# Causal product attention taken four heads at a time, with one entry of the maximum pass per unit and all column sums on TensorE

## The chip, the cores and the metric

The kernel runs on one core of one Trainium2 chip, as one program. Its time is the device time of one execution in microseconds: 2868.46 us is the median of 3 runs (2866.81 to 2870.78). The profile shows one more execution. TensorE is PE in the rows, VectorE is DVE, ScalarE is ACT, GpSimd is POOL, and SyncE (SP) issues most DMAs.

## The reference

Five layers in a row over x of 2 x 2048 tokens x 512, all in fp32: a convolution with blockwise attention (a), a routed expert layer (e1), the attention that the change is in, and the same expert layer again (e2). The attention (16 heads of 32, T = 2048):

```python
def _L0_attn_b_ref(x, Wq, Wk, Wv, Wo):
    ...
    scores = jnp.einsum('bthd,bshd->bhts', q, k)
    mask = jnp.tril(jnp.ones((T, T), dtype=scores.dtype))
    scores = scores * mask
    attn = jax.nn.softmax(scores / T ** 0.5, axis=-1)
    out = jnp.einsum('bhts,bshd->bthd', attn, v).reshape(B, T, H * Dh)
    return out @ Wo
x = x + _L0_ffn_ref(_layernorm(x, axis=-1), L0_ffn_A, L0_ffn_B, L0_ffn_Wr, L0_ffn_br)
x = x + _L0_attn_b_ref(_layernorm(x, axis=-1), L0_attn_b_Wq, L0_attn_b_Wk, L0_attn_b_Wv, L0_attn_b_Wo)
x = x + _L0_ffn_ref(_layernorm(x, axis=-1), L0_ffn_A, L0_ffn_B, L0_ffn_Wr, L0_ffn_br)
```

The mask multiplies: a later key's score is 0, not minus infinity, so later keys still take part in the softmax, each with weight exp(-maximum). The kernel handles them by sums of the later values (`later`) and their number.

## The kernel before

Six stages follow each other with a barrier between: `conv_attention` (suffix _a), `routed_experts` (_e1), `project_qkv` (_p), `causal_product_attention` (_b), `project_context` (_o) and `routed_experts` again (_e2). `project_qkv` writes queries and keys to HBM, each split in a high and a low part (f32r), and values and later sums, a pair of heads (64 floats) at a time. The experts' weights are loaded and split once, in e1, and stay in SBUF for e2.

`causal_product_attention` goes over 16 pairs of heads. A sequence of 2048 queries is cut in 4 chunks of 512 (c). A unit is one key tile of 128 tokens (j) against the queries of one chunk that may see it: 40 units per pair, 28 of them 512 queries wide, four each of 384, 256 and 128, in all 17,408 columns, and the last unit of each chunk is the one of 128. For each unit and each of two heads:

- TensorE computes scores, keys by queries, over 97 rows: high by high, low by high, high by low (3 x 32), and a row that adds minus the query's maximum (L1697). They turn through 3 PSUM banks.
- ScalarE writes their exponentials to SBUF (L1779).
- Three units later TensorE multiplies values, with a column of ones for the sum, by the exponentials: fp32, 33 output rows, head 0 on partitions 0 to 32, head 1 on 64 to 96 of the same bank (L1715). GpSimd first masks the diagonal block (L1631).

The maxima must be there beforehand. While pair g is scored, 80 pieces of pair g+1 are computed in units 0 to 36: TensorE multiplies 128 queries by up to 512 keys over 96 rows (L1663, 3 banks), VectorE takes the maximum of each (L1797, L1799, L1804, L1806). For pair 0 the pieces stand ahead alone, from 1153 to 1206 us. VectorE's maxima are negated, transposed on TensorE, copied by ScalarE and written by a DMA as row 97 of the queries. At a chunk's end ScalarE copies products and sums out (L1764), TensorE transposes them (L1680), and VectorE adds the later part, divides and writes the result (L1833 to L1841), which goes out once per pair.

Each engine's order is written out in its function `at(e, g, u)`; semaphores alone join the engines. `for_pairs` runs pair 0, a loop of 7 times two pairs, and the last pair. The last pair, 2406 to 2464 us, has scores and products but no pieces.

## Time and profile before

| what | us |
|---|---|
| median of 3 runs | 2868.46 |
| profiled execution, its own time | 2865.49 |
| its span, first to last instruction | 2863.8 |
| stage a, to | 517 |
| e1 | 517 to 774 |
| project_qkv | 774 to 1144 |
| causal_product_attention | 1144 to 2474 |
| project_context | 2474 to 2606 |
| e2 | 2606 to 2864 |

TensorE is busy 93% of the span, VectorE 56%, ScalarE 38%, GpSimd 22%. The busy time of matmuls is a union of records, and a record runs from the issue of the first column to the modelled end of the last, so it hides how much work goes on at once. A row of a timeline gives the start, the length, and how many instructions it merges.

### The profile page before, as it was taken

The numbers are of one execution on the slowest core, as the hardware profiler recorded it, in microseconds if no ns is written. First come the engines' busy times: TensorE is split into PE (matmuls) and PEld (weight loads), VectorE is DVE, ScalarE is ACT, GpSimd is POOL, SyncE is SP. The second block draws the span as 40 slices with busy tenths as digits, with TensorE's granted clock in tenths as the row PEclk, the third lists the DMA queues.
The fourth block names the chain that finished last, engine by engine and source line by source line (L and its number), as shares of the span: only waits on it lengthen the run. The fifth ranks groups of instructions, "written<-read, shape, count | busy, mean of one in ns | idle before, by whom it ended". The sixth has DMA issues, their size and how long they took to land. (4 is left out here: it accounts for less than half of the span.)

```text
span 2863.8 us, 41039 instructions
## 1 busy us (share of the span) xinstructions
PE 2655.2 (93%) x12304; PEld 1646.7 (57%) x12304; DVE 1605.8 (56%) x3751; ACT 1091.6 (38%) x2488; POOL 624.5 (22%) x537
## 2 busy tenths in 40 slices
PE   6999998699799998799999999999999999796999
PEld 5777776487577776444444444444444443375787
DVE  4555555567343321767766676767766664133764
ACT  3444544111022121055555555555555456311111
POOL 1334332223034231111111111111111111001321
PEclk9999999899899999599999999999999999898999
DMA  4111210332345554713233333322333320382342
GB/s 116 45 45 44 76 41 30 104 132 88 130 156 165 167 176 147 126 37 59 62 61 61 62 67 67 61 51 47 63 60 62 56 56 8 97 221 98 107 132 74
DMA packets 374713, 247.45 MB, mean 86 GB/s; under 512 B 276016, under 2 KB 282800, under 8 KB 374576
## 3 DMA queue, kind: packets, MB, share of 16 engines
q1 hardware_dynamic: 372400, 237.66, 31.9%
q0 software_dynamic: 2176, 8.39, 0.9%
q14 instruction: 103, 0.84, 0.1%
q8 instruction: 34, 0.56, 0.1%
HBM read 153.47 MB, written 92.27 MB: 86 GB/s over the span
## 5 line engine op out<-in xcount | busy, mean ns | idle before, releaser
L1779 ACT ACTIVATE exps_b<-banks_b 128x512 f32<-128x512 f32 (+3 forms) x1280 | 611.7, 531 | 578.7 <-PE banks_b L1697 564.2
L1797 DVE TENSOR_REDUCE piece_peaks_b<-banks_b 128x1 f32<-128x512 f32 (+3 forms) x1152 | 659.8, 598 | 299.6 <-PE banks_b L1663 292.7
L1715 PE MATMUL banks_b<-exps_b,values_b 128*33 128x512 f32 (+3 forms) x2560 | 598.4, 549 | 0.0
L1663 PE MATMUL banks_b<-keys_b,queries_b 96*128 96x512 f32 (+3 forms) x1280 | 522.5, 436 | 19.7 <-DMA keys_b<-kT 17.8
L1663 PEld LDWEIGHTS banks_b<-keys_b,queries_b 96*128 96x128 f32 x1280 | 241.3, 197 | 424.8 <-DVE piece_peaks_b L1797 223.2
L1631 POOL TENSOR_TENSOR exps_b<-exps_b,since_b 128x256 f32<-128x256 f32 x256 | 186.1, 727 | 1045.6 <-ACT exps_b L1779 1045.3
L1697 PE MATMUL banks_b<-queries_b,keys_b 97*128 97x512 f32 (+3 forms) x1280 | 385.4, 381 | 21.7 <-ACT exps_b L1779 13.5
L1697 PEld LDWEIGHTS banks_b<-queries_b,keys_b 97*128 97x128 f32 x1280 | 236.4, 194 | 90.1 <-ACT exps_b L1779 37.6
L1715 PEld LDWEIGHTS banks_b<-exps_b,values_b 128*33 128x33 f32 x2560 | 96.0, 110 | 188.4 <-issue 164.7
L1003 ACT ACTIVATE xT_high_e<-banks_e 128x512 fp32r<-128x512 f32 x64 | 34.4, 602 | 282.6 <-PE banks_e L197 282.6
L396 POOL TENSOR_TENSOR probs_a<-probs_a,over_sums_a 128x512 f32<-128x512 f32 x64 | 65.9, 1040 | 294.9 <-DVE over_sums_a L722 294.9
L621 ACT ACTIVATE probs_a<-masked_a,minus_peak_a 128x128 f32<-128x128 f32 x256 | 99.0, 393 | 37.5 <-DVE minus_peak_a L717 37.5
L1799 DVE CUSTOM_DVE_ANT_0 scratch_b<-banks_b,upto_b 128x128 f32<-128x128 f32 x384 | 107.3, 279 | 0.0
L1083 DVE TENSOR_TENSOR hidden_e<-banks_e,gate_e 128x512 f32<-128x512 f32 x64 | 43.8, 690 | 112.0 <-PE banks_e L59 112.0
L57 PE MATMUL banks_e<-up_high_e,hiddenT_high_e 128*128 128x512 f32 x256 | 102.1, 399 | 0.2
L57 PE MATMUL banks_e<-down_high_e,xT_high_e 128*128 128x512 f32 x256 | 100.6, 393 | 1.4 <-DVE down_low_e L83 1.4
L58 PE MATMUL banks_e<-down_high_e,xT_low_e 128*128 128x512 f32 x256 | 100.9, 394 | 0.0
L58 PE MATMUL banks_e<-up_high_e,hiddenT_low_e 128*128 128x512 f32 x256 | 100.5, 393 | 0.0
L59 PE MATMUL banks_e<-up_low_e,hiddenT_high_e 128*128 128x512 f32 x256 | 100.1, 391 | 0.0
L59 PE MATMUL banks_e<-down_low_e,xT_high_e 128*128 128x512 f32 x256 | 99.6, 389 | 0.0
L1804 DVE TENSOR_TENSOR scratch_b<-banks_b,upto_b 128x128 f32<-128x128 f32 x128 | 36.3, 283 | 84.1 <-PE banks_b L1663 84.1
L1355 DVE TENSOR_TENSOR queries_low_p<-banks_p,queries_high_p 128x512 fp32r<-128x512 f32 x32 | 22.1, 690 | 108.1 <-ACT queries_high_p L1328 108.1
(251 smaller groups left out, 4342.3 us busy)
## 6 DMA issues: line engine op xcount, KB each, us to landing
queries_b<-qT SPq DMA_DIRECT2D x192, 128.0 KB, 3.0
keys_b<-kT SPq DMA_DIRECT2D x192, 128.0 KB, 3.1
x_e<-x SPq DMA_DIRECT2D x16, 1024.0 KB, 6.0
result_e<-x SPq DMA_DIRECT2D x16, 1024.0 KB, 5.5
x_a<-x SPq DMA_DIRECT2D x8, 1024.0 KB, 7.5
result_a<-x SPq DMA_DIRECT2D x8, 1024.0 KB, 5.4
x<-result_a SPq DMA_DIRECT2D x8, 1024.0 KB, 4.3
x<-result_e SPq DMA_DIRECT2D x8, 1024.0 KB, 7.4
```

The source lines that it names most:

```text
L57: pe.matmul(out, stationary.high[at], moving.high[mv], start=first, stop=False)
L58: pe.matmul(out, stationary.low[at], moving.high[mv], start=False, stop=False)
L59: return pe.matmul(out, stationary.high[at], moving.low[mv], start=False, stop=last)
L396: pool.tensor_tensor(probs[e][h][:], probs[e][h][:], over_sums[e][h][:].rearrange("p (t a) -> p t a", a=1).broadcast_to([P, TT, P]), ALU.mult,
L621: done = act.activation(probs[e][h][:, t, :], masked[h][:, t, :], ACT.Exp, bias=minus_peak[e][h][:, t : t + 1], scale=A_SCALE, accum_out=s ...
L1631: pool.tensor_tensor(corner, corner, since[:].rearrange("p (a q) -> p a q", a=1).broadcast_to([P, 2, P]), ALU.mult).then_inc(diagonal_mask ...
L1663: pe.matmul(banks[:, piece_bank(n), 0:width], queries[e][0:ROWS, h, tile(i)], keys[e][0:ROWS, h, CHUNK * k : CHUNK * k + width], start=Tru ...
L1697: pe.matmul(banks[:, score_bank(u, h), 0:width], keys[e][0 : ROWS + 1, h, tile(j)], queries[e][0 : ROWS + 1, h, q0 : q0 + width], start=Tr ...
L1715: last = pe.matmul(banks[64 * h : 64 * h + WITH_SUM, PRODUCTS + c % 2, CHUNK - width :], values[e][:, j, h, :], exps[u % KEPT][:, h, 0:wid ...
L1779: act.activation(exps[u % KEPT][:, h, 0:width], banks[:, score_bank(u, h), 0:width], ACT.Exp, scale=B_SCALE).then_inc(exp_done[h], 1)
L1797: last = dve.tensor_reduce(piece_peaks[:, h, i, k : k + 1], banks[:, piece_bank(n), 0:before], AX.X, ALU.max)
L1799: last = dve.tensor_tensor_reduce(scratch[n % (RING + 1)][:], banks[:, piece_bank(n), before : before + P], upto[:], 1.0, -BIG, ALU.mult, ...
```

## The change

Attention goes over 8 quads of four heads. Scores keep their form, but turn through two PSUM banks (4 and 5): score n waits until everything up to use n-2 of these banks is drained, in one counting of scores, transposed maxima and transposed results. The products have 32 output rows, one 32-partition strip of bank 6 per head, and a second set of four matmuls with a stationary matrix of ones makes each head's column sums in the same strips of bank 7. The lag between scores and products is 2 units.

The maximum pass uses the high parts alone, 32 rows per head, four heads on four strips of rows into banks 0 to 3. It has 36 entries a quad: 24 whole ones (128 queries by 512 keys, four heads), and three per chunk for the diagonal. Each of the 36 units that don't end a chunk has one entry, and entries run half a quad ahead. An entry waits until VectorE has taken the one before, from all four banks at once. Entries 0 to 17 of quad 0 run ahead alone.

At a chunk's end ScalarE copies products and sums (512 columns each), TensorE transposes both, ScalarE copies both results, VectorE normalises four tiles of 128 columns, and each chunk is stored. Queries and keys have one buffer, by chunk; maxima are made, transposed and written by chunk. The loop is three times two quads. `SHARED` is empty, so GpSimd adds nothing.

Outside this function: values, later sums and context lie by token (512 floats a row), which makes one DMA of four; and the experts' weights are loaded and split again in e2.

```diff
--- before.py
+++ after.py
@@ routed_experts, load of the weights @@
-            if load_experts:
-                for dst, src in experts.constants:
-                    sp.dma_start(dst, src).then_inc(experts.constants_loaded, 16)
-                for n in range(3):
-                    experts.weights.load(sp, n)
+            for dst, src in experts.constants:
+                sp.dma_start(dst, src).then_inc(experts.constants_loaded, 16)
+            for n in range(3):
...
@@ project_qkv, load and store by token @@
-                    for t in from_last:
-                        store_by_pair(v, values, t, values_stored)
+                    store_by_token(v, values, values_stored)
                     sp.wait_ge(bank_drained, start + K0 + KT)
                     store_split(kT, keys, keys_stored)
...
@@ causal_product_attention @@
+        entries = []
+        for c in range(QC):
+            entries += [("whole", TT * c + t, k) for t in range(TT) for k in range(c)]
+            entries += [("diagonal", c, c), ("third", c, c), ("second_and_fourth", c, c)]
+        ENTRIES = len(entries)
+        last_entry = [entries.index(("second_and_fourth", c, c)) for c in range(QC)]
+        LAG = 2
         KEPT = 5
...
+        SHARED = {0: (), 1: (), 2: (), 3: ()}
...
-        PIECE_BANKS, SCORE_BANKS, PRODUCTS = (0, 1, 2), (3, 4, 5), 6
...
+        PAIR_BANKS, OUT_BANK, SUM_BANK = (4, 5), 6, 7
...
+            def entry(e, g, ahead, n):
...
+                wait_for(pe, entry_taken, ENTRIES * q + n)
...
+                for at, i, j, tiles in blocks:
+                    for h in range(QUAD):
+                        rows = slice(B_DIM * h, B_DIM * (h + 1))
+                        last = pe.matmul(
+                            banks[:, h, P * at : P * (at + tiles)], queries_high[rows, tile(i)],
+                            keys_high[eq][rows, P * j : P * (j + tiles)], start=True, stop=True,
+                        )
+                last.then_inc(entry_filled, 1)
+
+            def take_bank(g, phase, use):
+
+                n = number(g, phase, use)
+                wait_for(pe, bank_drained, n - 1)
+                return pair_bank(phase, use)
...
-                for h in range(2):
+                    wait_for(pe, copied, 2 * (QC * g + c) - 1)
+                width = width_of(u)
+                for h in range(QUAD):
+                    rows = slice(B_DIM * h, B_DIM * (h + 1))
                     last = pe.matmul(
-                        banks[64 * h : 64 * h + WITH_SUM, PRODUCTS + c % 2, CHUNK - width :], values[e][:, j, h, :],
-                        exps[u % KEPT][:, h, 0:width], start=j == 0, stop=j == TT * c + TT - 1,
+                        banks[rows, OUT_BANK, CHUNK - width :], values[e][:, j, rows], exps[u % KEPT][:, h, 0:width],
+                        start=j == 0, stop=j == TT * c + TT - 1,
                     )
                 last.then_inc(products_done, 1)
...
+            def add_columns(g, c, what, width, first, last):
+
...
+                for h in range(QUAD):
+                    done = pe.matmul(
+                        banks[B_DIM * h : B_DIM * (h + 1), SUM_BANK, CHUNK - width :], ones[:], what[:, h, 0:width],
+                        start=first, stop=last,
+                    )
...
+            def at(e, g, u, phase):
...
+                if scored(phase):
+                    scores(g, u, phase, (0, 1))
+                if due:
+                    entry(e, g, ahead, n)
+                elif up is not None:
+                    products(ep, gp, up, phase, back)
+                if scored(phase):
+                    scores(g, u, phase, (2, 3))
+                if due and up is not None:
+                    products(ep, gp, up, phase, back)
+                if up is not None:
+                    sums(gp, up)
+                for c in turns_at(u, phase):
+                    turn_peaks(g, phase, c)
+                for c in ends_at(u, phase, LAG + 1):
+                    turn_sums(g, phase, int(u < LAG + 1), c)
...
+            def exponentials(g, u, phase, heads):
...
+                for h in heads:
+                    bank = filled(g, phase, ("scores", u, h))
+                    width = width_of(u)
+                    act.activation(exps[u % KEPT][:, h, 0:width], bank[:, 0:width], ACT.Exp, scale=B_SCALE).then_inc(
+                        bank_drained, 1
+                    )
...
+            def take_entry(g, n):
+                kind, a, k = entries[n]
+                dve.wait_ge(entry_filled, ENTRIES * g + n + 1)
+                four = banks[:, 0:QUAD, :]
+                if kind == "whole":
+                    dve.tensor_reduce(piece_peaks[:, :, a, 3 + k], four, AX.X, ALU.max).then_inc(entry_taken, 1)
...
```

The change puts another sequence on TensorE. In these rows a name with a line is one matmul instruction or a run of equal ones (x4), the last figure is outputs by columns streamed, and `REGISTER_ALU` computes a value to wait for. L1663 are pieces of the maximum pass, L1697 scores, L1715 products. Before, in the body of the loop over pairs, the products of one unit, two pieces and the two scores of another:

```order
L1715 MATMUL banks_b<-exps_b,values_b 33x256 x2
L1661 REGISTER_ALU
L1663 MATMUL banks_b<-keys_b,queries_b 128x512
L1661 REGISTER_ALU
L1663 MATMUL banks_b<-keys_b,queries_b 128x512
L1697 MATMUL banks_b<-queries_b,keys_b 128x512
L1696 REGISTER_ALU
L1697 MATMUL banks_b<-queries_b,keys_b 128x512
```

After, one unit of full width in the body of the loop over quads (L1835 is an entry of the maximum pass, L1871 scores, L1890 products, L1901 the column sums):

```order
L98 REGISTER_ALU
L1871 MATMUL banks_b<-queries_b,keys_b 128x512
L98 REGISTER_ALU
L1871 MATMUL banks_b<-queries_b,keys_b 128x512
L98 REGISTER_ALU
L1835 MATMUL banks_b<-keys_high_b,queries_high_b 128x512 x4
L98 REGISTER_ALU
L1871 MATMUL banks_b<-queries_b,keys_b 128x512
L98 REGISTER_ALU
L1871 MATMUL banks_b<-queries_b,keys_b 128x512
L1890 MATMUL banks_b<-exps_b,values_b 32x512 x4
L1901 MATMUL banks_b<-exps_b,ones_b 32x512 x4
```

One unit now has four scores in two twos with an entry between them, then four products and four column sums of 32 output rows each; before it had two scores, one or two pieces, and two products of 33 output rows.

The second place is ScalarE around the end of a chunk. Before (L1779 exponentials, L1764 the copy of products and sums out of PSUM):

```order
L1779 ACTIVATE exps_b<-banks_b 128x384 x2
L1779 ACTIVATE exps_b<-banks_b 128x256 x2
L1779 ACTIVATE exps_b<-banks_b 128x128 x2
L1779 ACTIVATE exps_b<-banks_b 128x512 x6
L1764 ACTIVATE sumsT_b<-banks_b 33x512 x2
L1779 ACTIVATE exps_b<-banks_b 128x512 x12
```

After (L1989 exponentials, L1995 and L1999 the copies of the products and of the sums, L1963 and L1965 the copies of both once they are transposed, L1972 the weights of the later tokens, L1957 the copy of the transposed maxima):

```order
L1972 ACTIVATE later_weight_b<-minus_peaks_b 128x16
L1989 ACTIVATE exps_b<-banks_b 128x512 x4
L1957 ACTIVATE minus_peaks_T_b<-banks_b 16x128
L1989 ACTIVATE exps_b<-banks_b 128x512 x4
L1995 ACTIVATE outT_b<-banks_b 128x512
L1999 ACTIVATE sumsT_b<-banks_b 128x512
L1989 ACTIVATE exps_b<-banks_b 128x512 x4
L1963 ACTIVATE turned_out_b<-banks_b 128x512
L1965 ACTIVATE turned_sums_b<-banks_b 128x16
```

A chunk's end had two copies of 33 rows for two heads; it now has two copies of 128 rows for four heads, and two more copies one unit later.

## Rows read from the trace of the kernel before

**Rows 1.** The page: busy us, share of the span, instructions of each engine.

```profile
PE 2655.2 (93%) x12304; PEld 1646.7 (57%) x12304; DVE 1605.8 (56%) x3751; ACT 1091.6 (38%) x2488; POOL 624.5 (22%) x537
```

**Rows 2.** Windows by stage: length, busy us of five engines, PEclk, DMA, GB/s.

```profile
1153.00:1206.00 53.00, 45.17 (x82) 23.20 (x82) 46.91 (x140) 0.39 (x2) 1.99 (x1) 0.50 0.66 119
...
1206.00:2406.00 1200.00, 1172.50 (x5054) 518.68 (x5054) 814.93 (x2245) 641.43 (x1351) 203.41 (x256) 0.98 0.30 57
...
2406.00:2464.00 58.00, 57.20 (x238) 18.82 (x236) 4.24 (x12) 40.29 (x84) 10.34 (x15) 1.00 0.05 10
...
2474.00:2606.00 132.00, 107.49 (x512) 88.96 (x512) 44.83 (x65) 18.97 (x33) 0.00 (x0) 0.93 0.74 198
...
517.00:774.00 257.00, 229.60 (x1120) 183.76 (x1120) 156.02 (x279) 43.30 (x83) 59.65 (x32) 0.95 0.32 107
...
2606.00:2864.00 258.00, 230.29 (x1120) 183.59 (x1120) 151.51 (x276) 39.56 (x80) 59.68 (x32) 0.94 0.30 99
```

**Rows 3.** Who waited for whom, 1206 to 2400 us: total us, times, longest.

```profile
ACT exps_b L1779 <- PE banks_b L1697: 543.1, 530, 5.2
```

**Rows 4.** Groups by form, 1206 to 2400 us: busy us, mean ns, idle before.

```profile
L1715 PE MATMUL banks_b<-exps_b,values_b 128*33 128x512 f32 x1672 | 446.4, 612 | 0.0
...
L1715 PE MATMUL banks_b<-exps_b,values_b 128*33 128x128 f32 x236 | 25.3, 294 | 0.0
...
L1779 ACT ACTIVATE exps_b<-banks_b 128x512 f32<-128x512 f32 x840 | 455.8, 594 | 412.8 <-PE banks_b L1697 399.4 <-issue 12.3
...
L1779 ACT ACTIVATE exps_b<-banks_b 128x128 f32<-128x128 f32 x118 | 26.4, 275 | 33.0 <-PE banks_b L1697 32.5
...
L1797 DVE TENSOR_REDUCE piece_peaks_b<-banks_b 128x1 f32<-128x512 f32 x720 | 480.9, 687 | 207.0 <-PE banks_b L1663 202.4
...
L1797 DVE TENSOR_REDUCE piece_peaks_b<-banks_b 128x1 f32<-128x128 f32 x120 | 34.5, 288 | 45.9 <-PE banks_b L1663 45.9
...
L1804 DVE TENSOR_TENSOR scratch_b<-banks_b,upto_b 128x128 f32<-128x128 f32 x119 | 33.7, 283 | 58.3 <-PE banks_b L1663 58.3
...
L1815 DVE TENSOR_SCALAR minus_peaks_b<-peaks_b 128x32 fp32r<-128x32 f32 x15 | 10.0, 669 | 0.5
```

**Rows 5.** Timeline, one unit of the last pair: start us, length us, engine, operation.

```profile
2430.44 0.73 PE L1697 MATMUL banks_b<-queries_b,keys_b 97*128 97x512 f32 x2
...
2431.03 1.09 ACT L1779 ACTIVATE exps_b<-banks_b 128x512 f32<-128x512 f32 x2 [0.56 <-PE banks_b L1697]
...
2431.10 1.05 PE L1715 MATMUL banks_b<-exps_b,values_b 128*33 128x512 f32 x4
2432.08 0.30 PEld L1697 LDWEIGHTS banks_b<-queries_b,keys_b 97*128 97x128 f32 x2 [0.84 <-issue]
```

**Rows 6.** Timeline, a unit with a piece in the middle pairs.

```profile
1894.62 0.63 PE L1697 MATMUL banks_b<-queries_b,keys_b 97*128 97x512 f32 x2
...
1895.05 1.08 ACT L1779 ACTIVATE exps_b<-banks_b 128x512 f32<-128x512 f32 x2 [0.34 <-PE banks_b L1697]
...
1895.09 0.40 PE L1663 MATMUL banks_b<-keys_b,queries_b 96*128 96x512 f32 x1
...
1895.42 1.05 PE L1715 MATMUL banks_b<-exps_b,values_b 128*33 128x512 f32 x4
```

**Rows 7.** Timeline, the last pair: an exponential and the weight load behind it.

```profile
2408.24 0.45 ACT L1779 ACTIVATE exps_b<-banks_b 128x128 f32<-128x128 f32 x2
...
2408.57 0.19 PEld L1697 LDWEIGHTS banks_b<-queries_b,keys_b 97*128 97x128 f32 x1 [0.22 <-ACT exps_b L1779]
```

**Rows 8.** Timeline, one plain fp32 product of 128x128x512 in project_qkv.

```profile
961.18 1.03 PE L1318 MATMUL banks_p<-values_p,after_p 128*128 128x512 f32 x2
```

**Rows 9.** Windows of line L479 alone: two 64-row tiles, 16 matmuls of 128 columns.

```profile
301.17:301.72 0.55, 0.55 (x5) 0.55 (x5) 1.00 1.08 417
301.72:302.16 0.44, 0.44 (x9) 0.44 (x8) 1.00 0.90 340
```

**Rows 10.** Waits in project_context, 2474 to 2606 us.

```profile
PEld banks_o L197 <- DVE Wo_low_o L83: 5.2, 1, 5.2
```

864 lines of the change are left out of this document (499 added, 365 removed).

## The prediction

> **What bounds the kernel now.** I read the page first, then the windows by stage, the waits and the forms of the attention, and last single units in the timeline. TensorE is busy 93% of the span [rows 1], and in the attention's middle 1172.5 of 1200 us at a granted clock of 0.98 [rows 2]. ScalarE waits 543 us for scores there [rows 3], so TensorE's order sets the pace. Only the pieces of pair 0 (53 us, clock 0.50) and the last pair (58 us) look different [rows 2]. So the change is worth what it does to TensorE's cycle in the attention, 1330 us from 1144 to 2474.
>
> What a cycle consists of. Two heads' products at 512 columns are four records that merge to 1.05 us [rows 5, 6]. The groups confirm it: 446.4 us over 418 such groups is 1.07, and 25.3 over 59 at 128 columns 0.43 [rows 4]. The slope is 1.66 ns a column, four passes at 2.4 GHz, and 0.2 us is the tail. One plain fp32 product of 512 columns takes 1.03 us as well [rows 8]: the two heads, in different strips of output rows, run beside each other for the price of one. A score's record is 0.40 us [rows 4], of which 0.21 is streaming; two in a row start 0.23 apart [rows 6]. Going into the products costs 0.12 (they start 0.33 after the matmul before [rows 6], 0.21 of it streaming). Leaving them costs 0.20: the next weight load is issued 0.98 after they start, 0.13 beyond their 0.85 [rows 5], and 0.10 of load is exposed (the merged pair of scores is 0.73 there against 0.63 [rows 5, 6]), less the 0.025 that the products lost in the same way.
>
> Check: a pair before streams 14.5 us of scores, 14.5 of pieces (17,408 x 2 columns each) and 29.0 of products; 40 x 0.32 of switches, 3.5 of pitch and some 4.5 at chunk ends make 78.8. Fifteen of these and 57.5 are 1240 against 1258 measured [rows 2]; the missing 18 are loop boundaries and the first 20 us at half clock.
>
> **The change part by part.** *The unit.* Only two banks carry scores, so score 2 waits for exponential 0 and score 3 for exponential 1. Handovers: 0.04 from score to exponential (a first score over at 1894.62 + 0.40, ScalarE starting at 1895.05 [rows 6]), 0.05 back (the first of two exponentials of 0.275, from 2408.24, is over at 2408.52, the load behind it starts at 2408.57 [rows 4, 7]), then 0.10 of load. Two exponentials take 1.09, so they start 0.49 apart and last 0.59 [rows 5]. For 512 columns from the first score's stream: exponential 0 at 0.44, exponential 1 at 0.93, both over at 1.03 and 1.52; score 2 at 1.18, score 3 at 1.67, products at 1.67 + 0.21 + 0.14 = 2.02, products and column sums until 3.73 if four strips run beside each other, 0.20 out: 3.93 us a unit. Without products and sums that is 2.22 us; with the exponentials' lengths scaled between those of 512 and 128 columns [rows 4] it is 1.91 at 384 and 1.74 at 256 (there the entry, not the exponential, holds score 2), and 1.00 in the 128 column unit, which has no entry and so does the products between its scores. A quad: 28 x 2.22 + 4 x (1.91 + 1.74 + 1.00) = 80.8.
>
> *Products and sums.* 8 x 17,408 columns at 2.4 GHz: 58.0 us a quad. Two column strips side by side are shown [rows 5, 8], four are not. Bounds: 58.0 if four fit, 116.0 if only two do. I take 58.0, as the row has no loss from one strip to two.
>
> *The entry* stands where score 2 waits anyway. In, it ends at 0.65 + 0.21 = 0.86 us if four strips of rows run at once, 1.5 if one after the other. Two 64-row strips do run at once: line L479 starts 5 matmuls in 0.55 us while one strip works, 9 in 0.44 when both do [rows 9]. Hidden in the first case, 0.3 us a unit in the second. I take hidden. VectorE: 687 ns for 512 columns and 288 for 128 [rows 4] give 1.04 ns an element and 0.155 fixed, so 2.29 us for 2048, below the 3.9 us of a unit. A diagonal takes two such passes, 4.6, and the third entry, then 0.7 + 1.8 and the final maximum (0.35 and 0.67 [rows 4]); three units have room for it, except at unit 2, where the units are short: 1.2 us a quad. VectorE's own sum is near 100 us a quad, so it does not bind.
>
> *Chunk ends.* Two copies of 512 columns as long as exponentials delay the next exponential by 0.5 us; the eight transposes cost 0.11 each (0.55 / 5 [rows 9]), and the next score waits for the copy of the first result, another 0.5: 1.87 us, four times 7.5. The bound below is 0.9 a chunk (the transposes alone), 3.7 a quad; above, 2.5. The maxima's transposes and copies: 0.8. GpSimd's masks are a unit and more ahead of their products; the peak row of chunk 3 is written at unit 21 and wanted at 24. Their cover is 3 units, 9 us.
>
> A quad: 80.8 + 58.0 + 7.5 + 0.8 + 1.2 = 148.3; eight 1186. Four loop boundaries instead of eight and the same slow start: 16. The last quad has no entries in its second half, and products between the scores save 0.64 in some 20 units: -13. Together 1189.
>
> *The pass ahead.* 18 entries alone: VectorE 12 x 2.29 + 9.3 x 2 = 46, fills at half clock 0.9 each where nothing covers them, 18 of them, 16: 62 us against 53 [rows 2]. Its first loads are two of 256 KB (queries and keys, high parts of one chunk) where six of 128 KB stood, so I let it start at 1149, four us earlier than 1153 [rows 2]. Scores begin at 1212 instead of 1206. The tail grows from 10 to 12.
>
> *Other stages.* The experts' weights reloaded: e1 with loading takes 257 us, e2 without 258 [rows 2], so 0, and at most 3. Context in rows of 2 KB instead of 256 B: TensorE waits 5.2 us for the weights behind those loads [rows 10]; I take 5, and 1 at the end of project_qkv.
>
> **Sum.** The attention ends at 1212 + 1189 + 12 = 2413 instead of 2474: -61, with the others -67. The profiled execution, 2865.5 us, becomes 2798.5; the median of the runs lies 3 us above that execution: 2801, said as 2800.
>
> **Rivals.** *1, slower: four strips of columns don't run four abreast.* All rests on L1890 and L1901. The gain of 67 us over 320 units is 0.21 us a unit, of 1.71; above that the change loses. Two abreast costs 58 us x 8 = 464: 3264. Three abreast at first and the fourth after, half of that: 3030. For it: four streams of 128 fp32 rows at once are nowhere in the trace. Against it: the second strip costs nothing.
> The Trainium skill, TensorE: Matmul & The Clock Gate, Measured speedup vs the span model, has three column tiles at 2.38 times one, not 3. By that factor products and sums would grow by a quarter of 58 us a quad, some 120 us in all, and the kernel would come to an estimated 2920. At two strips the trace disagrees (1.05 against 1.03 us), and three or four no run here shows.
> *2, same or slower: the entry's four matmuls run one after the other.* Then score 2 starts at 1.72, 0.3 us a unit later, 10 us a quad: 2880. Against it L479 [rows 9], though with half as many strips.
> *3, faster: chunk ends and boundaries hide.* Transposes fall into waits: 60 us less, 2740. Against it: before, the same copies showed in the 4.5 us a pair.
> *4: the clock.* TensorE waits more in the new cycle. If the granted clock fell to half, 0.50 as in the pass ahead [rows 2], 58.0 + 40 us a quad more make 3550. Against it: the last pair streams 1.28 of 1.64 us [rows 5] at 1.00 [rows 2], the new unit 2.8 of 3.93.
>
> **Chances.** Forecast 0.66 (own range 2750 to 2855), rival 1 0.13, rival 2 0.08, rival 3 0.10, rival 4 0.03. The range 2725 to 2900 leaves out rivals 1 and 4 and a little of the rest. About 0.2% (6 us) is what a measurement tells from no change. Faster: 0.75; within: 0.04 (edges of the forecast and rival 2); slower: 0.21.
>
> **What would show it.** Right: a full unit of 3.9 us, groups of 8 records of products in 1.05 us, score 3's load waiting for ScalarE in every unit; L1835's four records starting together; VectorE's pass of 2048 near 2.29 us; attention from 1144 to about 2413; e2 as long as before. Wrong: 8 records merging to 1.5 us or more (rival 1); 0.85 us of entry (rival 2); no wait of TensorE on ScalarE; PEclk below 0.9; TensorE waiting on VectorE's entries in full units.

## The result

The changed kernel takes 2855.48 us (median of 6 runs, 2848.73 to 2859.08), the one before 2871.74 us (6 runs, 2866.81 to 2874.88). The ratio is 0.9943, with a 95% interval of 0.993 to 0.9957: 16 us faster, where 67 were forecast. The direction was right and the time lies inside the range, but the gain is a quarter of the forecast. What failed is the part of the sum that the prediction gave to the first seven units of a quad and to the turns of the loop; the part for full units held.

### The profile page after: what moved, and what is told of

It is laid out like the page before. It is cut to its first block and busy times, and to the rows that moved or that the text cites. A ratio compares the mean times of both kernels' runs of the same rounds, so it can differ in the third digit from the quotient of the medians.

```text
span 2849.6 us, 42259 instructions
## 1 busy us (share of the span) xinstructions
PE 2570.5 (90%) x15264; PEld 1537.8 (54%) x15264; DVE 1505.8 (53%) x1898; ACT 1090.0 (38%) x2523; POOL 610.5 (21%) x452
## 5 line engine op out<-in xcount | busy, mean ns | idle before, releaser
L1989 ACT ACTIVATE exps_b<-banks_b 128x512 f32<-128x512 f32 (+3 forms) x1280 | 616.8, 532 | 448.3 <-PE banks_b L1871 427.5
L2027 DVE TENSOR_REDUCE piece_peaks_b<-banks_b 128x4 f32<-128x2048 f32 x192 | 440.3, 2293 | 333.0 <-PE banks_b L1835 332.5
L1871 PE MATMUL banks_b<-queries_b,keys_b 97*128 97x512 f32 (+3 forms) x1280 | 507.6, 452 | 48.0 <-ACT exps_b L1989 21.5
L1871 PEld LDWEIGHTS banks_b<-queries_b,keys_b 97*128 97x128 f32 x1280 | 219.8, 193 | 419.7 <-ACT exps_b L1989 221.8
L1778 POOL TENSOR_TENSOR exps_b<-exps_b,since_b 128x512 f32<-128x512 f32 x128 | 163.8, 1280 | 1098.0 <-ACT exps_b L1989 1098.0
L1890 PE MATMUL banks_b<-exps_b,values_b 128*32 128x512 f32 (+3 forms) x2560 | 311.5, 560 | 0.3 <-POOL exps_b L1778 0.2
L1901 PE MATMUL banks_b<-exps_b,ones_b 128*32 128x512 f32 (+3 forms) x2560 | 304.1, 548 | 0.0
L1835 PE MATMUL banks_b<-keys_high_b,queries_high_b 32*128 32x512 f32 (+3 forms) x1664 | 159.3, 424 | 76.0 <-DVE piece_peaks_b L2027 31.2
L1835 PEld LDWEIGHTS banks_b<-keys_high_b,queries_high_b 32*128 32x128 f32 x1664 | 74.6, 196 | 172.8 <-issue 87.8
L1901 PEld LDWEIGHTS banks_b<-exps_b,ones_b 128*32 128x32 f32 x2560 | 80.3, 114 | 145.9 <-issue 139.1
L2029 DVE TENSOR_TENSOR scratch_b<-banks_b,upto_b 128x2048 f32<-128x2048 f32 x32 | 73.3, 2292 | 94.6 <-PE banks_b L1835 94.0
L57 PE MATMUL banks_e<-up_high_we,hiddenT_high_e 128*128 128x512 f32 x256 | 101.8, 397 | 0.2
L59 PE MATMUL banks_e<-down_low_we,xT_high_e 128*128 128x512 f32 x256 | 100.8, 394 | 0.0
L59 PE MATMUL banks_e<-up_low_we,hiddenT_high_e 128*128 128x512 f32 x256 | 100.8, 394 | 0.0
L58 PE MATMUL banks_e<-down_high_we,xT_low_e 128*128 128x512 f32 x256 | 100.3, 392 | 0.0
L1890 PEld LDWEIGHTS banks_b<-exps_b,values_b 128*32 128x32 f32 x2560 | 51.3, 109 | 74.6 <-issue 67.8
```

What stands on the lines that cost most here:

```text
L57: pe.matmul(out, stationary.high[at], moving.high[mv], start=first, stop=False)
L58: pe.matmul(out, stationary.low[at], moving.high[mv], start=False, stop=False)
L59: return pe.matmul(out, stationary.high[at], moving.low[mv], start=False, stop=last)
L1778: pool.tensor_tensor(corner, corner, since[:].rearrange("p (a q) -> p a q", a=1).broadcast_to([P, QUAD, P]), ALU.mult).then_inc(diagonal_m ...
L1835: last = pe.matmul(banks[:, h, P * at : P * (at + tiles)], queries_high[rows, tile(i)], keys_high[eq][rows, P * j : P * (j + tiles)], star ...
L1871: pe.matmul(out[:, 0 : CHUNK - q0], keys[0 : ROWS + 1, j // TT, h, tile(j % TT)], queries[0 : ROWS + 1, c, h, q0:], start=True, stop=True, ...
```

## The profile after

The page of the changed kernel, the span and the rows that answer to [rows 1] and to the clock:

```profile
span 2849.6 us, 42259 instructions
...
PE 2570.5 (90%) x15264; PEld 1537.8 (54%) x15264; DVE 1505.8 (53%) x1898; ACT 1090.0 (38%) x2523; POOL 610.5 (21%) x452
...
PEclk9999999799989999589999989999899999898999
```

TensorE is busy 85 us less than in [rows 1], but the span is only 14.2 us shorter. The difference is idle time. Some of the work was also done at a lower clock, which adds to the busy time. Windows of the changed kernel (length, busy us of the five engines, granted clock, DMA share, GB/s): all scoring; units 0 to 6 of quad 4; the rest of quad 4; units 0 to 6 of quad 5, which open a turn of the loop.

```profile
1207.80:2452.40 1244.60, 1175.17 (x8201) 444.01 (x8198) 718.43 (x515) 675.23 (x1463) 201.65 (x191) 0.96 0.28 66
1839.50:1869.70 30.20, 26.01 (x199) 11.41 (x197) 17.01 (x14) 16.24 (x38) 8.09 (x9) 0.89 0.57 136
1869.70:1996.70 127.00, 120.12 (x847) 44.09 (x845) 78.25 (x54) 68.53 (x146) 17.78 (x16) 1.00 0.29 66
1997.30:2033.90 36.60, 29.33 (x198) 13.07 (x197) 17.01 (x14) 16.40 (x38) 7.57 (x8) 0.72 0.42 101
```

The first row is the step that missed: scoring lasts 1244.6 us, not 1189. The third row shows where it did not: over the 33 units from 7 on, the clock is 1.00 and TensorE is busy 95%. The second and fourth rows show the place. The first seven units of a quad take 30.2 us, 36.6 behind a turn of the loop; the clock is 0.89 and 0.72 there, a mix of its levels 2.4 and 1.2 GHz.

A full unit in the timeline (start, length, engine, operation) came out as forecast:

```profile
1959.61 2.28 ACT L1989 ACTIVATE exps_b<-banks_b 128x512 f32<-128x512 f32 x4 [1.68 <-PE banks_b L1871]
...
1960.26 0.19 PEld L1871 LDWEIGHTS banks_b<-queries_b,keys_b 97*128 97x128 f32 x1 [0.33 <-ACT exps_b L1989]
1960.26 0.99 PE L1871 MATMUL banks_b<-queries_b,keys_b 97*128 97x512 f32 x2
...
1961.18 1.06 PE L1890 MATMUL banks_b<-exps_b,values_b 128*32 128x512 f32 x8
...
1962.06 1.04 PE L1901 MATMUL banks_b<-exps_b,ones_b 128*32 128x512 f32 x8
...
1963.57 2.28 ACT L1989 ACTIVATE exps_b<-banks_b 128x512 f32<-128x512 f32 x4 [1.68 <-PE banks_b L1871]
```

From one row of exponentials to the next is 3.96 us (3.93 forecast). Eight records of products merge to 1.06 us, no longer than the four of [rows 5].

The exponentials' starts, unit by unit, give the rest. Us from the first exponential of one unit to that of the next, units 0 to 6; the forecast line follows from the prediction's own terms (score parts, products, 1.87 for the chunk ends in units 2 and 6, 1.2 for VectorE in unit 2):

| | 0 | 1 | 2 | 3 | 4 | 5 | 6 | sum |
|---|---|---|---|---|---|---|---|---|
| forecast | 3.1 | 2.3 | 6.5 | 2.3 | 3.1 | 2.65 | 5.8 | 25.75 |
| after, quad 4 | 3.0 | 2.8 | 7.0 | 4.3 | 4.4 | 3.4 | 5.3 | 30.2 |
| after, quad 5 (behind a turn of the loop) | 9.8 | 2.8 | 4.6 | 4.3 | 3.6 | 4.4 | 7.0 | 36.6 |

Unit 3, with 128 columns and no entry, takes 4.2 to 4.3 us in every quad but should take 2.3. The timeline of quad 4 says why, once one knows what GpSimd has in its queue. L1778 is the mask of a diagonal unit, L1768 the later part of a chunk:

```profile
1846.19 0.56 PE L1835 MATMUL banks_b<-keys_high_b,queries_high_b 32*128 32x128 f32 x8 [1.22 <-DVE piece_peaks_b L2038]
...
1847.13 1.94 PE L1890 MATMUL banks_b<-exps_b,values_b 128*32 128x512 f32 x8
...
1848.84 1.83 PE L1901 MATMUL banks_b<-exps_b,ones_b 128*32 128x512 f32 x8
...
1853.98 1.28 POOL L1778 TENSOR_TENSOR exps_b<-exps_b,since_b 128x512 f32<-128x512 f32 x1 [4.87 <-ACT exps_b L1989]
...
1855.40 1.07 POOL L1768 TENSOR_TENSOR later_part_b<-later_values_b,later_weight_b 128x512 f32<-128x512 f32 x1
...
1856.51 0.21 ACT L1972 ACTIVATE later_weight_b<-minus_peaks_b 128x16 f32<-128x16 f32 x1 [2.60 <-POOL later_part_b L1768]
...
1857.30 1.28 PE L1871 MATMUL banks_b<-queries_b,keys_b 97*128 97x512 f32 x2 [1.88 <-ACT exps_b L1989]
```

Two things stand here. The first three rows: TensorE waits 1.22 us for VectorE (1.2 was forecast), and the products and sums behind it take 1.94 and 1.83 us, not 1.06 and 1.04, as the clock is at 1.2 GHz. The window of these 3.4 us, and of 3.4 us behind the second wait, show it (the clock is the figure behind the busy times, 0.50):

```profile
1847.00:1850.40 3.40, 3.40 (x18) 0.59 (x16) 2.58 (x4) 0.66 (x2) 1.27 (x1) 0.50 0.81 209
1857.30:1860.70 3.40, 3.40 (x20) 1.48 (x20) 0.47 (x1) 1.52 (x3) 0.76 (x1) 0.50 0.00 0
```

The last four rows: at chunk 1's start ScalarE's later_weight waits for GpSimd's later_part of chunk 0. GpSimd makes this part in `weigh_later`, at the chunk's fourth unit and behind the mask of that unit, which itself waits for the unit's exponentials. ScalarE stands 2.60 us with the exponentials of unit 4 queued behind, TensorE 1.88 us for its third score, and its clock falls a second time. The waits of later_weight from 1212 to 2400 us:

```profile
ACT later_weight_b L1972 <- POOL later_part_b L1768: 20.8, 8, 2.6
```

The turn of the loop, before unit 0 of quad 3. "Issue" is time in which TensorE waited for nothing that the profile shows:

```profile
1678.78 1.22 PE L1871 MATMUL banks_b<-queries_b,keys_b 97*128 97x512 f32 x2 [4.12 <-issue]
...
1679.93 0.69 PE L1835 MATMUL banks_b<-keys_high_b,queries_high_b 32*128 32x128 f32 x7
1685.31 0.70 PE L1835 MATMUL banks_b<-keys_high_b,queries_high_b 32*128 32x128 f32 x9 [4.69 <-issue]
```

TensorE stops twice, the second time in the middle of an entry's 16 records, where nothing can be waited for. A turn costs 11.7 us: quads 1 to 6 take 943.2 us, and six like quad 6 (153.3) would take 919.8; the two turns share 23.4. The kernel before lost 5.6 at each of six turns, if its shortest middle pair (77.5 us) is a pair without a turn: pairs 1 to 14 take 1118.5 us where 14 times 77.5 would be 1085. That is 33.5 in all, an upper bound, as some pairs without a turn are longer too.

## The experiments

All are the changed kernel with the edits shown. Ratios are against the kernel before, on the same chip, with 95% intervals. "Unit" times are those of the first exponentials, as above.

**One edit each.** The first moves GpSimd's work.

```diff
-                if is_diagonal(u):
-                    mask_diagonal(g, u, phase)
...
                 for c in range(QC):
-                    if u == first_unit[c] + 3:
+                    if u == first_unit[c]:
                         weigh_later(g, c)
+                if is_diagonal(u):
+                    mask_diagonal(g, u, phase)
```

> One edit to the changed kernel: GpSimd calls weigh_later at a chunk's first unit, ahead of that unit's mask, and no longer behind the mask of the chunk's fourth unit. In the changed kernel ScalarE's later_weight at chunk 1's start waits 2.6 us for GpSimd's later_part of chunk 0 (20.8 us in 8 waits in all), which is still queued behind the four masks. Theory A (this wait delays exp 0 of unit 4, TensorE then waits for the exps, and its granted clock falls behind that): the waits of later_weight go to about 0, each quad of four heads loses 1 to 4 us, 10 to 30 us in all, and the second dip of the clock in a quad goes or shrinks. Rival B (the first unit's time is set by something else, or GpSimd's mask of unit 0, now 1.3 us later, becomes the wait): 0 to 5 us in all, and a wait for the mask shows on TensorE.

Measured: 2822.16 us, ratio 0.9834 (0.9814 to 0.9854), 31 us of 2871 below the changed kernel by the ratios, 28 by the profiles. Quad 6, units 0 to 6, and behind it the two rows of GpSimd and ScalarE at chunk 1's start:

```profile
2137.80:2164.80 27.00, 24.75 (x198) 11.37 (x197) 17.01 (x14) 16.19 (x38) 7.99 (x9) 0.94 0.63 151
...
2138.41 1.07 POOL L1768 TENSOR_TENSOR later_part_b<-later_values_b,later_weight_b 128x512 f32<-128x512 f32 x1
...
2144.44 0.56 PE L1835 MATMUL banks_b<-keys_high_b,queries_high_b 32*128 32x128 f32 x8 [1.22 <-DVE piece_peaks_b L2038]
...
2151.96 0.22 ACT L1972 ACTIVATE later_weight_b<-minus_peaks_b 128x16 f32<-128x16 f32 x1
```

27.0 us where the same units of the changed kernel's quads 4 and 6 took 30.2. Unit 3 takes 2.5 us in all eight quads instead of 4.3; later_weight stands without a wait, the part that it waits for is made 12 us ahead of it; the second dip of the clock (a fall to 1.2 GHz for a few us) is gone. No mask is late. Theory A holds, at the top of its range.

**The loop written out.**

```diff
-            with engine.Fori(0, (QUADS - 2) // 2) as r:
+            for r in range((QUADS - 2) // 2):
```

> One edit to the changed kernel: the hardware loop over the six middle quads is written out, so that no engine branches. In the changed kernel the two seams between its iterations take 11.5 us each beyond a seam without a branch (unit 39 7.0 instead of 2.5 us, unit 0 10.1 instead of 3.0). Theory A (the branch and the refill of the instruction streams cost it): both seams fall to a plain quad boundary, attention 20 to 23 us shorter. Rival B (fetching costs the same in straight code, spread out): under 5 us shorter, and small waits of kind issue appear all over. Rival C (longer code costs elsewhere: the stage starts later or streams stall more): slower.

Measured: 2847.42 us, ratio 0.9919 (0.9902 to 0.9935), 7 us less; by the profile scoring is 2.7 us shorter (1241.9). Two of its quads, which now look alike:

```profile
1368.30:1525.00 156.70, 148.95 (x1045) 56.68 (x1044) 95.26 (x68) 84.69 (x184) 25.31 (x25) 0.96 0.32 75
1525.00:1682.20 157.20, 149.17 (x1045) 56.68 (x1044) 95.26 (x68) 84.68 (x184) 25.38 (x25) 0.96 0.32 75
```

The turns are gone as A says, but each quad of the middle costs 157 us, not 153.3: units 7 to 23 take 63.2 instead of 62.1, units 24 to 38 59.4 instead of 58.4, and quad 0 of the changed kernel, which was never in the loop, shows these longer times too. A's mechanism holds and B's number: the turns went, but little was gained. B's mechanism is not seen, as the scores' waits of kind issue are no more than before (162.3 us against 161.6 from 1212 to 2400 us). Of the nearly 4 us that a quad costs more, 2.1 are these longer units; the rest lies in units 0 to 6 (31.8 us in place of 30.2), where the clock is low for 13.7 us at a stretch and not twice for 3.4. Why units 7 to 38 run nearly 2% slower written out was not settled.

The Trainium skill, Runtime: NRT & Kernel Launch, Instruction fetch mechanics, says that fetching runs ahead only in sequence and that a taken branch whose target is not in the two pages held must wait for its page. The two stops of 4.12 and 4.69 us agree with this, and so does their absence here, where no wait of kind issue on TensorE is above 1.7 us. The section gives this as one reason why kernels prefer full unrolling; here it brought 7 us of the 23.

**The maximum pass one entry later.**

```diff
-        AHEAD = ENTRIES // 2
+        AHEAD = ENTRIES // 2 - 1
```

> One edit to the changed kernel: the maximum pass runs 17 entries ahead and not 18, so that the three entries of a chunk's diagonal fall on units 1, 2 and 4 and not on 0, 1 and 2. In the changed kernel the entry of unit 2 waits 1.2 us for VectorE, TensorE is idle, and its granted clock is 1.2 GHz for the next 3.4 us, in which unit 2 takes 7.0 us instead of 4.6. Theory A (the idle time brings the dip): units 1 to 3 lose 1.2 us of wait and up to 2.4 us of dip in every quad, and the pass ahead of scoring is one entry (2.7 us) shorter: 10 to 30 us in all. Rival B (the dip follows from the narrow units themselves, whose matmuls are few, wherever the entries stand): only the wait and the entry go, 5 to 12 us, and the dips stay. Rival C (peaks of chunk 3 come too late for its first score): up to 3 us lost per quad, slower.

Measured: 2844.67 us, ratio 0.9908 (0.989 to 0.9926), 10 us less, though its profiled run, at 2853.4 us, was its slowest. Unit 2 takes 4.6 us in quads 1, 2, 4 and 6, so the dip is gone there; but unit 6 takes 7.6 to 8.2 us in quads 1 to 6, where it took 5.3 in the even ones, with the clock down behind the wait for later_part. In quads 3 and 5, behind a turn, unit 2 became longer (4.6 to 7.0 and 6.8). One stall was shortened and the dip moved to the next one. Neither A nor B alone describes it; C is out.

**Part of the column sums added up on GpSimd first.** The kernel before did not do this; its sums came with the products, from a column of ones. The second line goes with the first: it says for which add the buffer of a chunk's first shared unit must be kept.

```diff
-        SHARED = {0: (), 1: (), 2: (), 3: ()}
+        SHARED = {0: (), 1: (), 2: (0, 2, 4, 6), 3: (0, 2, 4, 6, 8, 10)}
...
-                        held_by = before + 1 if opens_sharing(before) else before
+                        held_by = before + 2 if opens_sharing(before) else before
```

> One part of the change undone in part: in chunks 2 and 3 the exps of units 0, 2, 4, 6 (and 8, 10) are added up by GpSimd into one tile, which TensorE then sums over the rows once. TensorE loses 10 sums of 128x512 and gains 2 in each quad, 8 x 0.86 us = 6.9 us. Theory A (TensorE is the bound in the full units, and GpSimd's adds, some 5 us for 128x2048 at the 1.28 us that a mask of 128x512 took, fit between): a full unit without its sum takes 3.1 us, attention 45 to 55 us shorter. Rival B (ScalarE's exps and their order set the unit's time, so that only part of a missing sum comes back): 3.4 to 3.7 us, 15 to 30 us shorter. Rival C (GpSimd is late: an add takes over 7 us, exps tiles are held and ScalarE waits for share_added, or VectorE's maxima slow down beside it): no gain or slower.

Measured: 2822.16 us, ratio 0.9828 (0.9811 to 0.9844), 33 us less; by the profile scoring is 24 us shorter. A full unit without its sum takes 3.1 us, as A says, but some units grew, unit 32 up to 6.8 us, so the gain is that of rival B. Around one of them (the rows of DVE and POOL that matter):

```profile
1945.54 4.56 POOL L1796 TENSOR_TENSOR shared_b<-shared_b,exps_b 128x2048 f32<-128x2048 f32 x1 [2.41 <-ACT exps_b L1989]
1946.53 3.61 DVE L2051 TENSOR_SCALAR minus_peaks_b<-peaks_b 128x16 fp32r<-128x16 f32 x1
...
1952.39 0.50 PE L1835 MATMUL banks_b<-keys_high_b,queries_high_b 32*128 32x512 f32 x4 [2.03 <-DVE piece_peaks_b L2027]
```

Sixteen elements a partition take VectorE 3.61 us, elsewhere 0.17. It ends at 1950.14, GpSimd's add at 1950.10: an operation on VectorE stood still until GpSimd's was over, and TensorE waited 2.03 us for the entry behind it. That is the last part of rival C.

**Combinations.** The first two edits of order together: weigh_later moved, and 17 entries ahead.

> Two edits to the changed kernel: GpSimd's weigh_later at a chunk's first unit, and the maximum pass 17 entries ahead in place of 18. With the first alone, unit 2 of the six middle quads still takes 6.4 to 7.3 us, with TensorE at 1.2 GHz for 3.4 us of it, and 5.3 us in the last quad, where no dip falls; with the second alone, unit 2 took 4.6 us in even quads and the dip stood at units 5 and 6 instead. Theory A (a dip follows a stretch in which TensorE stood idle, and these two waits are the idle stretches of a quad): with both gone no dip is left in a quad away from the loop's seams, unit 2 takes 4.6 us, units 0 to 6 about 24 to 25 us in place of 27.1, and attention is 15 to 20 us shorter than with the first edit alone. Rival B (the dip follows from the narrow units themselves): a dip of 1.5 to 2.5 us stays somewhere in units 1 to 6, and 3 to 8 us come back.

Measured: 2808.21 us, ratio 0.9782 (0.9766 to 0.9798), 15 us below weigh_later moved alone; by the profile 18. All scoring, and units 0 to 6 of quad 6:

```profile
1205.40:2408.30 1202.90, 1158.97 (x8205) 441.08 (x8202) 720.78 (x516) 674.96 (x1463) 200.12 (x189) 0.98 0.29 68
2122.30:2146.90 24.60, 23.18 (x198) 10.87 (x197) 17.01 (x14) 16.20 (x39) 7.98 (x9) 1.00 0.79 169
```

24.6 us at a clock of 1.00, three quads so (1, 4 and 6); in quad 2 unit 2 still takes 6.2, with a dip. By its size theory A holds, but its cause does not cover all: the second edit shortens TensorE's wait before the entry from 1.22 us to 0.69 and does not remove it, and this wait is the same, 0.68 to 0.69, in quad 2 and in the three quads without a dip. With these two lines moved the kernel stands at -63 us, where the forecast of the change was -67. That is near by chance in part: the second line also takes away half of the 9.6 us of waits for VectorE that the forecast had counted, and scoring begins 4 us earlier.

The same move of weigh_later with the loop written out:

> Two edits to the changed kernel: GpSimd's weigh_later at a chunk's first unit, and the loop over the six middle quads written out. Written out alone, the loop gave back its two seams (23 us) but each of the six quads became about 1.1 us longer in units 7 to 23, 1.0 in units 24 to 38 and up to 1.6 in units 0 to 6, so that 3 us of it were left. Theory A (the costs add up): 3 to 8 us shorter than with weigh_later moved alone. Rival B (part of what the written-out quads lost was only where the dips of the clock fell): 10 to 18 us shorter than with weigh_later moved alone.

Measured: 2806.15 us, ratio 0.9775 (0.9759 to 0.9792), 17 us below weigh_later moved alone: Rival B. Unit 2 takes 5.0 to 5.3 us in quads 2, 4 and 5 and 6.9 in 1, 3 and 6, though TensorE waits 1.05 us before the entry in quads 2 and 4 as in 1, 3 and 6. So a wait of equal length may be followed by a dip or not, and costs found one at a time did not add up.

Then idle time as the cause of the dip by itself, on the kernel with weigh_later moved: work that is thrown away, put ahead of the place where TensorE waits for VectorE.

```diff
                     out = take_bank(g, phase, ("scores", u, h))
+                    for _ in range(4 if u == 2 and h == 1 else 0):
+                        pe.matmul(
...
+                        )
                     pe.matmul(
```

> The kernel with weigh_later moved alone (maximum pass 18 entries ahead again), and in every unit 2 four more matmuls of the second head's scores into the same bank ahead of the one that counts: work whose result is overwritten, so that TensorE is busy in the 1.2 us in which it otherwise waits for VectorE before the entry (four times some 0.2 us). Theory A (the granted clock falls behind the stretch in which TensorE idles): the idle time before the entry goes from 1.2 to about 0.4 us, no dip follows it away from the loop's seams, and unit 2 takes 5.3 us in place of 6.9, so that 5 to 12 us come back although there is more work. Rival B (the dip comes from the narrow matmuls of units 0 to 2 or falls by itself there): unit 2 stays at 6.9 us or becomes longer, 0 to 8 us slower.

Measured: 2813.11 us, ratio 0.9792 (0.9774 to 0.981), 12 us by the ratios below the same kernel without the added work, but 7 by the profiles, of which unit 2 accounts for 5 (three quads of 1.6). The timeline of quad 6 (the added lines shift later line numbers by 6; L1896 are the products):

```profile
2138.68 0.56 PE L1835 MATMUL banks_b<-keys_high_b,queries_high_b 32*128 32x128 f32 x8 [0.75 <-DVE piece_peaks_b L2044]
...
2139.60 1.06 PE L1896 MATMUL banks_b<-exps_b,values_b 128*32 128x512 f32 x8
```

In the same place without it TensorE had waited 1.22 us, and the eight records took longer:

```profile
2145.35 1.32 PE L1890 MATMUL banks_b<-exps_b,values_b 128*32 128x512 f32 x8
2146.43 1.95 PE L1901 MATMUL banks_b<-exps_b,ones_b 128*32 128x512 f32 x8
```

More work, less time: unit 2 takes 5.3 us in quads 1, 2 and 6, as A says, though 6.9 in quad 4 still, behind the same wait of 0.74 us. That less idle time makes a dip rarer fits this; that it is the whole cause does not.

Sharing sums once more, on top of the two edits:

> Three edits to the changed kernel: weigh_later at a chunk's first unit, the maximum pass 17 entries ahead, and every second full unit of chunks 2 and 3 summed by GpSimd into one tile. Sharing alone took the full units that lose their sum from 3.96 to 3.1 us (54 us in all by 8 x 8 such units less what the flushes cost), but attention got only 24 us shorter, as unit 32 and 33 took up to 6.8 us, unit 2 8.1, and the clock fell more often. Theory A (the lost part is VectorE's minus_peaks, which waits for the end of GpSimd's add: 3.61 us instead of 0.17, and so delays the next entry and TensorE): the same operation still takes up to 4 us here, and the kernel is 15 to 25 us faster than without the third edit. Rival B (GpSimd is simply late with the masks): TensorE's products wait for the mask, and the gain is below 15 us.

Measured: 2742.74 us, ratio 0.9556 (0.954 to 0.9572), 65 us below the two edits, and not the 15 to 25 that theory A took over from the run of sharing alone. Quad 6 of it, and all scoring:

```profile
2066.20:2206.90 140.70, 137.12 (x981) 53.26 (x980) 95.65 (x68) 84.67 (x184) 61.92 (x33) 1.00 0.31 72
...
1203.30:2340.20 1136.90, 1097.03 (x7685) 422.62 (x7682) 726.64 (x516) 675.18 (x1463) 492.32 (x253) 0.99 0.30 72
```

Eight sums fewer are 6.8 us a quad (147.5 to 140.7, in quads without a dip), some 54 in all; the other 11 are dips and turns that became shorter. The maxima now fall one entry later, and the tensor_scalar that took 3.61 us takes at most 0.52, so it no longer holds TensorE up: theory A was wrong that this operation would still take up to 4 us.

> The kernel of three edits (weigh_later at a chunk's first unit, 17 entries ahead, shared sums) with a fourth: VectorE writes the negated maxima straight out of the last tensor_reduce, so that the tensor_scalar between two tiles, which waited for GpSimd's add (3.61 us instead of 0.17), is gone. Theory A (the tensor_scalar that waits for GpSimd costs what sharing did not give): no unit of 6.8 us at units 31 to 33, fewer dips, 8 to 20 us faster than with three edits. Rival B (tensor_reduce is held up by GpSimd as well, or the delay of VectorE was covered): within 4 us of it.

```diff
-                dve.tensor_scalar(
-                    minus_peaks[:, c, :], peaks[:].rearrange("p h t -> p (h t)"), -1.0, None, ALU.mult
-                ).then_inc(peaks_negated, 1)
+                dve.tensor_reduce(
+                    minus_peaks[:, c, :].rearrange("p (h t) -> p h t", t=TT),
+                    piece_peaks[:, :, TT * c : TT * c + TT, :], AX.X, ALU.max, negate=True,
+                ).then_inc(peaks_negated, 1)
```

Measured: 2746.73 us, ratio 0.9566 (0.955 to 0.9582), no difference: Rival B in its second form, the delay was gone already.

Two of three units shared, (0, 1, 3, 4, 6) and (0, 1, 3, 4, 6, 7, 9, 10):

> The kernel of four edits (weigh_later moved, 17 entries ahead, shared sums, negated maxima), with two of three full units shared and not every second: units 0, 1, 3, 4, 6 of chunk 2 and 0, 1, 3, 4, 6, 7, 9, 10 of chunk 3. TensorE loses three more sums of 0.86 us in a quad, 20 us in all; GpSimd's adds take 4.56 us each, 9.1 us for two in three units that would last 10.2 us. Theory A (GpSimd keeps up): 15 to 21 us faster than with every second unit. Rival B (GpSimd comes late with adds or the masks behind them, so that ScalarE waits for an exps tile or TensorE for a mask): under 10 us faster, or slower, with waits for GpSimd on ScalarE or TensorE. Rival C (a unit without its sum is bound by VectorE's entry of 2.29 us and its handover, so that two in a row take more than 3.1 us each): 5 to 15 us faster.

Measured: 2897.09 us, ratio 1.0093 (1.0076 to 1.0109), 150 us slower than with every second. None of the three: ScalarE doesn't wait for GpSimd and TensorE for no mask, and two shared units in a row take 3.1 us each. But units 17 and 29 take 12 us:

```profile
1969.36 4.14 DVE L2060 TENSOR_TENSOR denominator_b<-turned_sums_b,later_count_b 128x16 f32<-128x16 f32 x1
...
1973.54 4.91 POOL L1796 TENSOR_TENSOR shared_b<-shared_b,exps_b 128x2048 f32<-128x2048 f32 x1
...
1974.39 4.61 DVE L2067 TENSOR_TENSOR out_b<-numerator_b,over_sum_b 128x512 f32<-128x512 f32 x1
1978.93 2.28 DVE L2027 TENSOR_REDUCE piece_peaks_b<-banks_b 128x4 f32<-128x2048 f32 x1
1981.26 1.12 PE L1835 MATMUL banks_b<-keys_high_b,queries_high_b 32*128 32x128 f32 x16 [7.53 <-DVE piece_peaks_b L2027]
```

Two operations of the normalise, each with both inputs in SBUF, stand still beside two adds in a row: the first takes 4.14 us instead of 0.17, the last 4.61 instead of 0.69. The entry's reduction behind them starts some 8 us later, and TensorE waits 7.53 us. If so, the places of the adds matter and not their number. The last run keeps the number. It also has the second line of the earlier sharing edits (`before + 2`), which the run just shown did not need as its first two shared units follow each other:

```diff
-        SHARED = {0: (), 1: (), 2: (), 3: ()}
+        SHARED = {0: (), 1: (), 2: (0, 2, 4, 5, 7), 3: (0, 2, 4, 5, 7, 8, 10, 11)}
```

> The kernel of four edits (weigh_later moved, 17 entries ahead, shared sums, negated maxima), with as many units shared in chunk 3 as in the pattern that became slower (eight, and five in chunk 2), but not the ones around a normalise: units 0, 2, 4, 5, 7 of chunk 2 and 0, 2, 4, 5, 7, 8, 10, 11 of chunk 3. In the slower pattern GpSimd added at unit 28 as VectorE normalised: out<-numerator,over_sum took 4.61 us in place of 0.69 and TensorE waited 7.5 us before the next entry, in units 17 and 29. Theory A (what cost there is VectorE's operation with two inputs in SBUF beside a running add of GpSimd, not the number of adds): no unit above 5.5 us away from the quad's start, three sums of 0.86 us fewer in a quad than with every second unit shared, 12 to 21 us faster than that. Rival B (GpSimd's share of the time is itself too much, its adds come late): units of 7 us and more stay, and it is slower than with every second unit shared. Rival C (a chunk whose last full unit is shared lets the adds run into the masks of the diagonal units): gain under 10 us, and TensorE waits for masks in units 20 to 22 or 36 to 38.

Measured: 2733.51 us, ratio 0.9515 (0.9491 to 0.9538): 164 us below the other places by the medians, and by the ratios 12 and 15 below the two kernels that share every second unit. Its group of that operation, over 1212 to 2340 us, and all scoring:

```profile
L2067 DVE TENSOR_TENSOR out_b<-numerator_b,over_sum_b 128x512 f32<-128x512 f32 x31 | 21.5, 693 | 2.6
...
1205.10:2334.20 1129.10, 1081.71 (x7489) 417.99 (x7490) 718.71 (x486) 675.19 (x1463) 601.09 (x277) 0.98 0.31 73
```

693 ns each. Units 7 to 38 have none above 4.7 us. Theory A. Quads 1, 2 and 4 show unit 2 at 6.2 to 6.3 us again, 1.6 us more than quad 6, which costs some 5 in all. The wait before it is the same in quad 1, which has the dip, and in quad 6, which has none:

```profile
1355.62 0.39 PE L1835 MATMUL banks_b<-keys_high_b,queries_high_b 32*128 32x256 f32 x4 [0.69 <-DVE scratch_b L2029]
...
2068.26 0.39 PE L1835 MATMUL banks_b<-keys_high_b,queries_high_b 32*128 32x256 f32 x4 [0.68 <-DVE scratch_b L2029]
```

Last, the three edits with the loop written out:

> The kernel of three edits (weigh_later moved, 17 entries ahead, shared sums) with the loop written out. Its two seams cost 5.0 and 2.5 us at unit 39 and dips of the clock behind them, some 12 to 15 us; written-out quads have been 2 to 3 us longer each away from unit 2, 12 to 18 us for six. Theory A (both as before): within 5 us of the kernel with the loop. Rival B (without seams the clock no longer falls in any quad, which gives more than the sum of the two): 5 to 12 us faster.

Measured: 2747.43 us, ratio 0.9563 (0.9547 to 0.9579), 2 us from the kernel with the loop by the ratios: Theory A.

## Why the prediction was right and wrong

What held:
- *The unit.* 3.96 us for 3.93; from first score to first score 3.63 for 3.62 (1.91 and 1.71) where its scores have 384 columns, and 2.31 for 2.28 (1.00 and 1.28) in the 128 column unit.
- *Products and sums.* The 58.0 a quad stands: eight records in 1.06 and 1.04 us, so rival 1 is out. This was a choice without a row for four strips, and it came out. The Trainium skill's 2.38 for three column tiles (TensorE: Matmul & The Clock Gate, Measured speedup vs the span model) doesn't fit this kernel's four: they run at the price of one.
- *The entry.* Its four records merge to 0.50 us and no full unit waits for them: hidden, rival 2 is out. VectorE's pass of 2048 takes 2293 ns (2.29).
- *Chunk ends.* From score to score unit 14 takes 5.77 to 5.82 us, unit 26 5.80 to 6.00 in quads 0 to 6, for 5.80 (2.22, 1.71 and 1.87): they did not hide, rival 3 is out.
- *The pass ahead* was forecast at 63 us and took 56.9: scores began at 1207.8, not 1212.

What failed:
- *"GpSimd's masks are a unit and more ahead of their products."* True of the masks, but the step costed GpSimd's queue at nothing and did not look at what stands behind them: weigh_later of chunk 0, for which ScalarE waits at chunk 1's start with the exponentials of unit 4 queued behind. Before, GpSimd's part was made once a pair; made by chunk, it comes due after four short units. With its dip of the clock it is worth 31 us (the run that moves it; 28 by the profiles), 1.7 to 4.8 us in each quad.
- *Rival 4 and the clock.* The prediction priced the clock only as a whole that falls or not. In fact it falls for a few microseconds once or twice in every quad, behind the short units where TensorE waits: 1.6 us at unit 2 (6.9 against 5.3), more at units 5 and 6. The 1.2 us of VectorE's stall was right, what follows it was left out. 17 entries ahead brings 15 us, but not all of that was missed: scoring also begins 4 us earlier, and half of the stall, which was in the sum, is gone.
- *"Four loop boundaries instead of eight and the same slow start: 16."* There are two turns in the new loop, not four, and they cost 23.4 us; with some 4 for the slow start 27. A turn of the longer body costs 11.7 us, about twice a turn before (at most 5.6).

The sum: a quad without a turn takes 153.5 us on average for 148.3 (seven times 5.2 is 36), the last 142.7 for 135.3 (7), boundaries 27 for 16 (11). That is 54 of the 55.6 us between 1244.6 and 1189. Against it scores began 4 us early and the tail is 4 shorter. The first matmul of project_context stands 13.4 us earlier, where the attention's end was forecast 61 earlier.

*Other stages.* Forecast -6, measured about -1. TensorE's stretch in project_context is 118.2 us for 120.8, but the wait for the weights stayed:

```profile
PEld banks_o L202 <- DVE Wo_low_o L88: 5.2, 1, 5.2
```

That is the very 5.2 of [rows 10], so the form of the context's rows was not what it hung on. From project_context's last matmul to the end of the span, which is the second routed_experts, the time is 263.4 us for 261.7: the reload of the weights costs at most 1.7, inside the "at most 3".

One part of the change could be had cheaper: every column sum on TensorE. Sharing part of them gives 65 us when the two stalls are mended. What each other part of the change costs by itself was not measured, as no run takes one back alone. The four-head unit, the one entry and the two banks did what was forecast.

What stays open: what makes the clock fall at unit 2 in one quad and not in another behind the same wait (in the last pattern 0.68 to 0.69 us in quads 1, 2, 4, 6 and 7, of which the first three have a dip), and why straight code is nearly 2% slower than the same units in a loop.

## What to carry to other kernels

When work is cut into shorter pieces, go through each queue for what now comes due earlier: an engine with 80% idle time can still hold up another if the wanted instruction stands behind one that waits. A stall of one or two microseconds on TensorE may cost as much again in clock behind it (1.6 us here), and dips move, so judge stalls together. Long adds on GpSimd were cheap where VectorE had no operation with two SBUF inputs and no tensor_scalar from SBUF to SBUF beside them; choose the places, then the number.

## What the runs showed of the hardware

- Two kinds of VectorE operations on SBUF stood still until a running add of GpSimd was over: tensor_scalar of 16 elements 3.61 us for 0.17, tensor_tensor of 16 and of 512 4.14 for 0.17 and 4.61 for 0.69. Its reductions did not (2293 ns with and without adds), nor did the tensor_tensor with one input in PSUM (2292). The Trainium skill, SBUF — State Buffer, Who interferes with whom, states just this: two SBUF inputs, or a tensor_scalar in its two-port mode, wait for GpSimd, a reduction does not. The traces agree; TensorE's wait behind them was 2.03 us for one and 7.53 for two in a row.
- Four strips of 32 output rows with full fp32 products of 512 columns run at once: 8 records in 1.06 us, where two strips took 1.05 for 4.
- The turn of a loop with a body of two quads stopped TensorE twice, 4.12 and 4.69 us; written out, the stops are gone.
- Work added in a wait made the kernel 12 us faster (7 by the profiles): in three of four quads behind no turn the clock then stayed up. The same wait came with and without a fall of the clock.
